# Late cores with three and four token tiles and ten first blocks, and a new order in the first stage

### What is the reference?

```python
x = x + _L0_attn_ref(_layernorm(x), w_qkv, b_qkv, w_out, b_out)   # causal, 16 heads of 128
x = x + _L0_ffn_ref(_layernorm(x), w1, b1, w2, b2)
# x: (4, 2048, 2048) f32
# ffn: h = gelu(x @ q(w1).T + b1); out = h @ q(w2).T + b2, with 8192 hidden columns
# q(w) = sign(w) * (|w| >= 0.7 * mean|w|)
```

### Which lines change?

The lists of the class `Late` change, with its map of memory and with `wq`, the place of each quantised block. In both kinds of core the value weights' loads wait for other things, the sync queue's loads of tiles 4 and 5 lose a wait, TensorE takes its first value products in another order, the sums of the last part's layer norm stand at other blocks (`F1S`), and one small activation moves behind ScalarE's first DMA issues.

```diff
@@ class Late
-    PARTS = [(0, 4), (4, 7)]
+    PARTS = [(0, 3), (3, 7)]
-    OFF, STEP = 31, 3.69
-    SQ_D, BND_D, MAX_D, EXP_D, MASK_D, ADD_D, HL_D, DEN_D, AO_D = 6, 17, 3, 1, 3, 8, 13, 20, 10
+    OFF, STEP = 31, 3.55
+    SQ_D, BND_D, MAX_D, EXP_D, MASK_D, ADD_D, HL_D, DEN_D, AO_D = 6, 16, 2, 1, 3, 8, 13, 20, 10
...
-          16: ["s"], 18: ["s"], 20: ["s"], 22: ["s"], 24: ["s"], 27: ["w"], 28: ["w"], 29: ["w"]}
-    QV = {5: 1, 7: 1, 9: 1}
-    QL, QM, QE = 1, 1, {1: 1, 3: 1, 5: 1}
+          16: ["s"], 18: ["w"], 20: ["w"], 21: ["s"], 22: ["s"], 23: ["s"], 24: ["w"], 25: ["s"], 26: ["w"],
+          28: ["w"]}
+    QV = {5: 1, 7: 1, 9: 1, 20: 1, 22: 1, 26: 1, 29: 1}
+    QL, QM, QE = 1, 0, {2: 1, 5: 1}
+    F1S = 2
...
-    FIRST = [(fc, 0) for fc in range(8)] + [(fc, 1) for fc in range(8)]
-    STRETCH = 8
-    DW = {6: 0, 7: 3}
+    FIRST = [(fc, p) for p in range(2) for fc in range(10)]
+    STRETCH = 10
+    DW = {8: 0, 9: 4}
@@ class Early
+    F1S = 4
@@ sync_program
-                    if n in (4, 5):
-                        q.wait_ge(sem["wv02" if n == 4 else "wv03"], 16)
@@ gpsimd_program, wv_load
                         if g == 0 and p == 0:
-                            gp.wait_ge(*stw(2))
+                            gp.wait_ge(*stw(0))
+                        if g == 0 and p >= 1:
+                            gp.wait_ge(sem[f"wv0{p - 1}"], 16)
@@ scalar_program (the two lines come from scalar_start)
                 s.dma_start(out=cn, in_=cons).then_inc(sem["cld"], 16)
+                s.wait_ge(sem["one"], 2)
+                s.activation(out=TWARM, in_=ONEC, func=AF.Ln, bias=EPSC)
...
-                    if f == 2:
+                    if f == C.F1S + 1:
                         ln2_rstd(NPT - 1)
@@ tensor_program
                 transposes(2)
-                for n in range(2):
+                v_chain(2, 0, 1)
+                for n in range(3):
                     v_chain(n, 1, 2)
-                v_chain(2, 0, 2)
                 transposes(3)
-                for n in range(3):
+                v_chain(3, 0, 2)
+                for n in range(4):
                     v_chain(n, 2, 3)
-                v_chain(3, 0, 3)
+                transposes(4)
                 for n in range(4):
                     v_chain(n, 3, 4)
-                nv = 4
-                transposes(4)
-                for i in range(5, NK):
+                v_chain(4)
+                transposes(5)
+                nv = 5
+                for i in range(6, NK):
...
-                    if f == 2:
+                    if f == C.F1S:
                         t.wait_ge(sem["lnv"], 3 * lp)
                         ln2_sum(lp, L.acc1, "a1", 15 * NPT)
...
-                        if f == 2 and dc == 10:
+                        if f == C.F1S + 1 and dc == 0:
                             t.wait_ge(sem["lnv"], 3 * lp + 1)
                             ln2_sum(lp, L.acc2, "a2", 15 * NPT)
```

More of the change, by code:

```diff
@@ L264, in freed_by @@
     if not C.EARLY:
-        return (k - 8 if k < 13 else k - 5, lastp)
+        return (k - 10 if k < 15 else k - 5, lastp)
     if k < 30:
@@ L322, in __init__ @@
         self.wob = lambda j: b16(z1 + j * 2048 if j < 2 else r1 + (j - 2) * 2048, 2048)
-        self.rsb = lambda n: f32(z3 + 768 * (n % 3), 384)
-        self.sq2 = lambda n: f32(z3 + 2304 + (n % 2) * 1024, 512)
+        self.rsb = lambda n: f32(z3 + 1024 * (n % 3), 512)
+        self.sq2 = lambda n: f32(z3 + 3072 + (n % 2) * 1024, 512)
         def x2s(j, p):
             if p == 0:
-                return f32(r2 + j * 2048 + 1024, 512)
-            return f32(z3 + 4352 + j * 768 if j < 2 else r1 + (j - 2) * 1024, 384)
+                return f32(r2 + j * 2048 + 1024, 384)
+            return f32(z3 + 5120 + j * 1024 if j < 2 else r1 + (j - 2) * 1024, 512)
         self.x2s = x2s
@@ L333, in __init__, with x2npair @@
         self.mean = f32(r1 + 30720, 512)
-        self.rstd = lambda p: f32(z3 + 5888 if p == 0 else r1 + 28672, 512)
+        self.rstd = lambda p: f32(z2 + 6144 if p == 0 else r1 + 28672, 512)
         def x2pair(e, p):
             if p == 0:
[L338 to L341, removed]
+                return f32(r2 + e * 4096, 2048).rearrange("p (c s) -> p c s", s=1024)[:, :, 512:896]
+            o = z3 + 5120 if e == 0 else r1 + (e - 1) * 2048
+            return f32(o, 1024).rearrange("p (c s) -> p c s", s=512)
         self.x2pair = x2pair
-        self.x2n = lambda dc, p: b16((z2 if p == 0 else z3) + dc * Late.W[p], Late.W[p])
-        self.x2npair = lambda e, p: b16((z2 if p == 0 else z3) + 2 * e * Late.W[p], 2 * Late.W[p]).rearrange(
-            "p (c s) -> p c s", s=Late.W[p])
+        def x2npair(e, p):
+            w = Late.W[p]
+            o = z2 + 768 * e if p == 0 else (z3 + 1024 * e if e < 7 else r1 + 31744)
+            return b16(o, 2 * w).rearrange("p (c s) -> p c s", s=w)
+        self.x2npair = x2npair
+        self.x2n = lambda dc, p: x2npair(dc // 2, p)[:, dc % 2, :]
         def wq(k):
-            if 5 <= k < 8:
+            if 5 <= k < 10:
                 s = 4 * (k - 5) + 1
                 return [(b16(r2 + (s + 2 * q) * 1024, 1024), 1024 * q) for q in range(2)]
-            return [(b16(ring[k % 5 if k < 5 else (k - 8) % 5], 2048), 0)]
+            return [(b16(ring[k % 5], 2048), 0)]
         ring = [z1 + 4096, z1 + 6144, z3 + 7168, z1, z1 + 2048]
@@ L1099, in slot_free @@
                             s.wait_ge(sem["f2m"], k - 69)
-                    elif k < 8:
+                    elif k < 10:
                         if k >= 5:
@@ L1498, in scalar_start @@
             s.dma_start(out=ident, in_=cbf[:, 0:128]).then_inc(sem["idl"], 16)
-            s.wait_ge(sem["one"], 2)
-            s.activation(out=TWARM, in_=ONEC, func=AF.Ln, bias=EPSC)
         def tensor_start(t):
```

### What did one profiled run look like?

How to read it: one execution, slowest core, us unless ns; L and a number is a source line. 1 busy time by engine, 2 the same in 40 slices (tenths; PEclk the granted TensorE clock), 3 DMA queues, 4 the chain that set the end, 5 groups by cost and what they waited for, 6 DMA issues and landing times.

```text
span 1706.6 us, 27320 instructions; the slowest of 8 cores (1689.4 to 1706.6 us)
## 1 busy us (share of the span) xinstructions
PE 1641.4 (96%) x8507; PEld 823.1 (48%) x8507; DVE 923.3 (54%) x1241; ACT 989.9 (58%) x1245; POOL 158.7 (9%) x255
## 2 busy tenths in 40 slices
PE   3799999999999999998997899999999999999999
PEld 2354444444445445444453455555555555555554
DVE  3842112688888887888668533333443344434442
ACT  4543445788888888787455677777654333333330
POOL 0000000111111111112544000000000000000000
PEclk9999999999999999999999999999999999999999
DMA  8937998644544544548994788888845565566651
GB/s 188 289 104 197 270 289 289 169 132 131 155 137 132 158 133 137 149 137 145 261 321 157 270 304 299 306 290 298 291 169 188 192 219 215 191 218 227 214 188 65
DMA packets 62628, 350.69 MB, mean 205 GB/s; under 512 B 7696, under 2 KB 12432, under 8 KB 27792
## 3 DMA queue, kind: packets, MB, share of 16 engines
q1 hardware_dynamic: 39168, 284.71, 48.3%
q0 software_dynamic: 13376, 45.62, 13.8%
q10 hardware_dynamic: 9936, 18.52, 3.0%
HBM read 368.21 MB, written 14.68 MB: 224 GB/s over the span
## 4 chain that ended last, share of the span: by engine, by line
PE 86%; DMA 6%; DVE 3%; issue 3%; ACT 1%; POOL 0%; SPq 0%; POOLq 0%; DVEq 0%; ACTq 0%
PE ps L1462 23%; PE ps L1452 21%; PE ps L1274 19%; PE ps L1234 11%; PE ps L1296 4%; PE ps L1315 4%; DMA AR<-xg 3%; DMA AR<-w 2%; PE ps L1358 1%; PE ps L1324 1%; DMA AR<-wvr 1%; DVE AR L708 1%; DVE AR L791 1%; DMA x2d<-AR 0%; DMA AR<-xtr 0%
## 5 line engine op out<-in xcount | busy, mean ns | idle before, releaser
L791 DVE SCALAR_TENSOR_TENSOR AR<-AR,small 128x2048 bf16<-128x2048 f32 (+1 forms) x131 | 302.5, 2319 | 311.8 <-ACT AR L1117 311.8
L1117 ACT ACTIVATE AR<-AR,small 128x2048 bf16<-128x2048 f32 (+1 forms) x131 | 256.5, 1960 | 292.7 <-PE ps L1462 238.6
L1452 PE MATMUL ps<-AR 128*128 128x384 bf16 (+1 forms) x2048 | 393.9, 355 | 10.2 <-DVE AR L791 6.0
L1274 PE MATMUL ps<-AR 128*128 128x512 bf16 (+1 forms) x1536 | 393.6, 370 | 0.9 <-DVE AR L648 0.9
L1462 PE MATMUL ps<-AR 128*128 128x512 bf16 (+1 forms) x2048 | 387.6, 352 | 1.1 <-ACT AR L1176 1.1
L997 ACT ACTIVATE AR<-AR 128x2048 f32<-128x2048 f32 x128 | 244.0, 1906 | 133.3 <-DMA AR<-w 120.0
L1452 PEld LDWEIGHTS ps<-AR 128*128 128x128 bf16 x2048 | 201.1, 98 | 202.1 <-issue 19.5
L1462 PEld LDWEIGHTS ps<-AR 128*128 128x128 bf16 x2048 | 200.4, 98 | 188.3 <-issue 1.5
L1049 ACT ACTIVATE AR<-ps,small 128x512 bf16<-128x512 f32 (+2 forms) x416 | 251.0, 632 | 67.0 <-PE ps L1296 26.3
L708 DVE TENSOR_TENSOR AR<-AR 128x512 f32<-128x512 bf16 (+3 forms) x384 | 227.8, 593 | 56.8 <-ACT AR L1049 35.6
L1234 PE MATMUL ps<-AR 128*128 128x512 bf16 x1024 | 227.1, 383 | 5.3 <-DMA AR<-wvr 5.3
(11 more groups left out here) (85 smaller groups left out, 840.0 us busy)
## 6 DMA issues: line engine op xcount, KB each, us to landing
AR<-w SPq DMA_DIRECT2D x256, 1024.0 KB, 6.7
AR<-wkq POOLq DMA_DIRECT2D x32, 512.0 KB, 7.1
AR<-xg SPq DMA_DIRECT2D x15, 1024.0 KB, 19.5
AR<-wvr POOLq DMA_DIRECT2D x16, 512.0 KB, 13.3
AR<-wor POOLq DMA_DIRECT2D x16, 512.0 KB, 16.1
AR<-x2d ACTq DMA_DIRECT2D x16, 448.0 KB, 7.9
AR<-xtr POOLq DMA_DIRECT2D x16, 256.0 KB, 3.0
x2d<-AR POOLq DMA_DIRECT2D x16, 256.0 KB, 7.9
```

Of the source, the lines that this page charges most:

```text
L791: inst = v.scalar_tensor_tensor(out=buf, in0=stg(n)[:, o:o + buf.shape[1]], scalar=TC[1 if k < 64 else 2], in1=buf, op0=ALU.is_ge, op1=ALU ...
L1117: inst = s.activation(out=buf, in_=stg(n)[:, o:o + buf.shape[1]], func=AF.Sign, scale=SGN_S, bias=TB[1 if k < 64 else 2])
L1274: inst = t.matmul(bank(qc % 2)[:, 0:w], wt[:, dc * 128:(dc + 1) * 128], L.xt(dc)[:, c0:c0 + w], start=(dc == 0), stop=(dc == 15))
L1452: inst = t.matmul(bank(fbank(f))[:, 0:w], wcol(fc, dc), L.x2n(dc, p), start=(dc == 0), stop=(dc == 15))
```

### How fast was the old version?

| | before |
|---|---|
| three timed runs | 1704.81, 1736.39, 1773.1 us (median 1736.39) |
| profiled execution: its own time | 1708.17 us |
| its span, slowest core (core 7) | 1706.6 us |
| spans of cores 0 to 3 (early) | 1689.4, 1692.1, 1691.5, 1693.4 us |
| spans of cores 4 to 7 (late) | 1699.2, 1705.8, 1690.6, 1706.6 us |
| core 7: busy PE, DVE, ACT, POOL | 1641.4 (96%), 923.3, 989.9, 158.7 us |
| chain that ended last, by engine | PE 86%, DMA 6%, DVE 3%, issue 3%, ACT 1% |
| mean DMA rate, core 7 | 205 GB/s |

### Did it help?

The edit cost 2.8% of the run time.

The kernel became slower. Against the kernel before, the ratio of the times is 1.0279, 95% interval 1.0254 to 1.0304. Four runs took 1752.49 to 1755.33 us, median 1754.3. The profiled execution took 1752.49 us, with spans of 1689.5, 1696.8, 1695.3 and 1694.2 us on the early cores and 1750.0, 1744.4, 1744.8 and 1750.4 us on the late ones. So all of the loss lies on the late cores.

A forecast was written before the change was run, and what follows sets the result against it. TensorE, busy for 96% of the slowest core's span, was taken as the bound, so only its idle places could pay. Late cores: 1706.6 less 4 (first stage) less 9 (seam) is 1694 us, range 1681 to 1733.

The forecast's parts named there:

- One score chunk more per head: Heads, late cores: one score chunk per head comes on top, with the same columns in all; no time charged for it.
- The first stage gives 4 us back on every core: First stage: of 30.0 us TensorE waits for normalised tiles and first value weights, 4 us come back, early cores too.
- The seam gains 9 us on late cores: Out projection to first FFN product: 18.8 us were lost; about 10 of VectorE's 12 us lag should go, gain 9 us.
- The wider last part's passes are balanced by fewer quantisations: Seam, late cores: last part's passes grow 16 times 0.3 us, 5 us; two quantisations fewer, 2 times 2.47, 5 us: even.
- Early cores fall to about 1690 us: Early cores' spans: at up to 1693.4 us before, expected to fall to about 1690 us.
- The way to the slower side: Released tile loads take bandwidth from value weights and the wider last part is normalised too late: 1718 us.

### Why was the prediction wrong?

A little faster was forecast, 1694 us in a range of 1681 to 1733; the kernel took 1754.3, 2.8% more than before (1.0254 to 1.0304). The range was drawn wide for the spread of the times before (1704.81 to 1773.1 us), and the four times after, within 2.9 us of one another, still lie outside it. The main cause is a held key buffer in the heads of the late cores: with the split of the query tiles at 3 instead of 4, one of the last score chunks of a head reads key tile 3. That tile lies in the first key group, whose buffer VectorE wants to overwrite with later keys five schedule steps earlier. VectorE stood idle for 2.3 us in each head before that eviction (a copy out of PSUM), the reading of a maximum behind it held a PSUM bank, and TensorE waited for the bank. A head grew from 31.71 to 33.07 us. With only that chunk moved forward among the others, the kernel took 1736.1 us, 1.8% over before instead of 2.8%, and the heads of one core 499.0 us instead of 517.0. The loads of the first stage cost another 14 us (1740.6 us with their old waits alone, 1722.8 with both undone), and the rest, 1.0% over before, lies in the seam between the out projection and the first FFN product.

- **One score chunk more per head, "with the same columns in all", put at nothing.** This is the step that failed most, with 20.5 us in the heads of the slowest core. The columns are indeed the same, and with the chunk moved there is almost no loss (499.0 us against 496.5 before), so the count of work was right. But the prediction asked only how much work there was, and not which buffers each chunk keeps in use and until when. Before, the last user of the first key group was chunk 14 of a head's 26 (counted from 0), after it chunk 25 of 27. The nearest rival, that the products whose maxima bound the scores were placed earlier, was undone alone: 1749.3 us, a ratio of 1.0255 (1.0231 to 1.028), and the wait of VectorE unchanged (31.8 us in 14 heads instead of 32.3).
- **The first stage gives 4 us back on every core.** It cost 10.5 us on the slowest core and 9.8 on an early one (core 3: first key projection at 171.1 us before, 180.9 after). The prediction noted that the value weights are loaded one behind another and that the tiles no longer wait, and took the same bytes for the same time. But each load of weights, beside the tiles' loads, took 9.0 to 13.6 us, so that the fourth landed at 62.5 us instead of 38.9, and TensorE waited 14.7 us for value weights instead of 5.3. With the old waits put back on the loads alone, the stage ended 11.8 us sooner (280.2 instead of 292.0 us) and the kernel took 1740.6 us, so the new order of TensorE's products isn't to blame. Whether the serial waits or the released tiles weigh more is open.
- **The seam gains 9 us on late cores.** It lost 12.5 us (out projection 4.3, first FFN product 8.2). The prediction took VectorE's own load for the reason why it was behind, and a longer second pass (the 16 products of the second part) for the cure. It overlooked that VectorE also waits there for a residual load that ScalarE issues, 9.96 us at one eviction even before the change, and 12.98 after. The first pass had become shorter by a quarter (384 columns and not 512), and the weight loads and sums that ScalarE does in it had not, so ScalarE came late to issue the residual loads of the second pass. With the held buffer and the loads undone and four of those sums moved out of the first pass, the wait fell from 13.99 to 2.84 us and the out projection of the four late cores from 130.5 us in the mean to 125.1, which is what it took before the change (125.4); with four moved out of the second pass instead the wait stayed at 13.74. The first FFN product stayed at 417.1 us in the mean of the late cores, against 410.6 before the change: there TensorE waits 8.8 to 13.4 us for the last part's sum, before the change 0.9 on the slowest core, and why that sum is late is open. How much of the kernel's time the moved sums are worth stays open too: ratios of 1.0071 (1.0047 to 1.0094) and 1.0103 (1.0084 to 1.0123) overlap.
- **The wider last part's passes are balanced by fewer quantisations.** The passes took 1.22 us instead of 0.95, as said. But the sum counts the two quantisations that leave the last part's normalisation and not the four, of 2.3 to 4.5 us each, that the change places between the second part's evictions, where before there was none. They are VectorE's work at the point where it was behind; no run moved them, so their price is not shown.
- **Early cores fall to about 1690 us.** They stayed where they were, 1689.5 to 1696.8 us, for two reasons of opposite sign: 9.8 us lost in the first stage, and 8.2 us won in the first FFN product (511.2 to 503.0 us on core 3). The second fits the later place of the last part's sum, which no run undid: TensorE's wait for it fell from 8.9 to 1.3 us there. With the old loads (and the chunk moved, which is for late cores only) early cores ended at 1677.4 to 1683.3 us, 9 to 14 us sooner than before the change.
- **The way to the slower side** that was named (bandwidth taken from the value weights, and a last part normalised late, 1718 us) shows in the rows, in both halves: the weights landed late beside the tiles' loads, and the last part's sum kept TensorE waiting for 10.0 us. It lacked the largest term, the held buffer: with that one alone undone the kernel took 1736.1 us, still 1.8% over before.

### What carries over to other kernels?

When a split point of tiles moves, list for each double-buffered tile the last instruction that reads it, before and after, and compare its place with the step at which the in-order engine overwrites it. Equal work says nothing of that. When a pass becomes shorter, look at what other engines and queues were scheduled per block of it, above all loads that they issue: their work did not become shorter. Loads that wait for one another each pay for what runs beside them: compare when the last of them lands, before and after. The DMA rate of the window hides it, as it can stay full (298 GB/s here) with the bytes that nobody waits for.

### What was not expected of the hardware?

- A wait of TensorE of 0.59 us in a list cost more than it says: the start behind it was 0.76 us late in each head, and with the smaller delays of a head that the list hardly shows, a head lost 1.35 us where the list of waits adds up to about 0.9 (8.6 and 3.9 us in 14 heads). Starts of matmuls set against their columns (a 512-wide one every 0.216 us) show it better.
- The first stage also lost clock. Between 40 and 86 us the granted clock was 0.93 before, 0.82 after and 1.00 with the old loads. In its lower stretches matmuls of 512 columns started 0.427 us apart instead of 0.216, the lower of the two levels (1.2 GHz): between 20 and 90 us 39 of them after, 16 before, and 7 with the old loads. That is at most 32 times 0.21, 6.7 us, of the 11.8 that the old loads gave back, less what TensorE would have waited for weights anyway. What made the clock fall is not separated from the waits by any run.
